# Two buffer rings resized, identity tiles kept split, and the second layer begun earlier

## The edit

The ring of raw tiles grows from 4 to 8, the ring of split tiles shrinks from 8 to 6; the splits run 4 tiles ahead of TensorE instead of 6. The start alternates quads of samples 0 and 1, and four quads precede the first tile (three of them transposed by then), where eight did; the other twelve of the first group are spread over its tiles. In group 0 the two halves of the first product of the weight alternate in another order of stages. Low-rank tiles are interleaved with the last tiles of the stage before them. All tiles with the identity added are among the 60 kept split, so `add_identity` (L944) runs only in the first half of group 0. On VectorE a tile step now does the rests of the first layer and its mask ahead of the rest of a weight tile. The loop over groups is written out on every engine.

```diff
-W_SLOTS = 8
-RAW_SLOTS = 4
+W_SLOTS = 6
+RAW_SLOTS = 8
-AHEAD = 6
-SP_AHEAD = 7
+AHEAD = 4
+LEFT_AHEAD = 6
+SP_AHEAD = 5
 FIRST_STAGES = [
-    ("A11", "B", B11, SIDE0, True), ("A12", "B", B21, SIDE1, False),
-    ("A11", "B", B12, None, True), ("A12", "B", B22, None, False), "L12", "L11",
+    ("A11", "B", B11, SIDE0, True), ("A11", "B", B12, None, True), ("A12", "B", B21, SIDE1, True),
+    ("A12", "B", B22, None, True), "L12", "L11",
...
+KEPT = ([n for n, entry in enumerate(TILES) if is_identity_tile(entry) or entry[0] == "gated"]
+        + [n for n in range(16) if n in (0, 1, 2, 3, 6, 9, 12, 14)]
+        + [n for n, entry in enumerate(TILES) if n >= 32 and entry[0] != "gated" and not is_identity_tile(entry)
+           and entry[8] not in (1, 4) and n % 2 == 0])
...
+def is_split_tile(g, n):
+    if g == 0:
+        return n < N_FIRST // 2 or not is_identity_tile(FIRST_TILES[n])
+    return not is_identity_tile(TILES[n]) if g == 1 else n not in KEPT
...
-FIRST_QUAD_STEPS = [4, 10, 15, 20, 25, 31, 37, 42, 48, 53, 59, 65, 71, 76, 82, 87, 93, 99, 107, 112, 117, 122, 127, 133]
+START_QUADS = 4
+FIRST_QUAD_STEPS = [-1, 3, 8, 13, 19, 24, 28, 33, 37, 42, 46, 50] + [int(50 + 5.4 * i) for i in range(1, 17)]
...
                 for n in range(n_tiles(g)):
                     for group, i, j in evictions_at(g, n, "ve"):
                         evict(group, i, j)
-                    if after is not None and is_diagonal(*after):
-                        add_identity(*after)
-                    if to is not None and is_split(*to):
-                        right_rests(*to)
+                    for group, q, h in halves_at(g, n, 3):
+                        if known(g, 0) and h == 1:
+                            act_head(group, q, 1)
+                        act_rests(group, q, h)
+                    for group, q in quads_at(g, n, 8):
+                        mask(group, q)
+                    for to in splits_at(g, n):
+                        right_rests(*to)
+                    for to in identities_at(g, n):
+                        add_identity(*to)
...
-            with pe.Fori(2, GROUPS - 1) as g:
+            for g in range(GROUPS):
+                if g == 2:
+                    pe.wait_ge(delta_ready, LAST_SPARE)
                 body(g)
-            body(GROUPS - 1)
```

More of the change, by code:

```diff
@@ L75, in tiles_of, with low_rank @@
     out = []
-    for stage in stages:
+    def low_rank(at, j):
+        half, source, first, starts = LOW_RANK[stages[at]]
+        out.append(("gated", half, source, first + j, 0, j, None, starts, at))
+    for at, stage in enumerate(stages):
         if isinstance(stage, str):
-            half, source, first, starts = LOW_RANK[stage]
-            out += [("gated", half, source, first + j, 0, j, None, starts, True) for j in range(2)]
+            if isinstance(stages[at - 1], str):
+                for j in range(2):
+                    low_rank(at, j)
             continue
@@ L84, in tiles_of @@
                 for k in (2 * pair, 2 * pair + 1):
-                    out.append((left, None, source, quarter, k, j, side, starts and k == 0, k == KH - 1))
+                    out.append((left, None, source, quarter, k, j, side, starts and k == 0, at))
+                if pair == KPAIRS - 1 and at + 1 < len(stages) and isinstance(stages[at + 1], str):
+                    low_rank(at + 1, j)
     return out
@@ L196, in build @@
         channels_loaded = sem("channels_loaded")
-        first_loaded = sem("first_loaded")
+        first_loaded = [sem(f"first_loaded{i}") for i in range(START_QUADS)]
         ids_loaded = sem("ids_loaded")
@@ L203, in build @@
         raw_loaded = [sem(f"raw_loaded{s}") for s in range(RAW_SLOTS)]
-        right_loaded = [sem(f"right_loaded{s}") for s in range(0, W_SLOTS, 2)]
-        right_stored = [sem(f"right_stored{s}") for s in range(0, W_SLOTS, 2)]
+        right_loaded = [sem(f"right_loaded{s}") for s in range(W_SLOTS)]
+        right_stored = [sem(f"right_stored{s}") for s in range(W_SLOTS)]
         build_loaded = [sem(f"build_loaded{s}") for s in range(2)]
@@ L266, in known @@
         def known(g, value):
-            return isinstance(g, int) and g == value
+            return g == value
         def is_last(g):
@@ L287, in is_split @@
         def is_split(g, n):
-            return known(g, 0) or known(g, 1) or n % 2 == 1
+            return is_split_tile(g, n)
+        all_tiles = [(g, n) for g in range(GROUPS) for n in range(n_tiles(g))]
+        all_splits = [at for at in all_tiles if is_split(*at)]
+        split_numbers = {at: i for i, at in enumerate(all_splits)}
+        all_stored = [(g, n) for g, n in all_splits
+                      if (g == 0 and n < N_FIRST // 2 and is_identity_tile(FIRST_TILES[n])) or (g == 1 and n in KEPT)]
@@ L303, in raw_loads, with slot_of @@
[L303 to L308, removed]
+            return split_no(g, n) // RAW_SLOTS + 1
+        def slot_of(g, n):
+            return tile_no(g, n) % W_SLOTS
+        right_load_counts, right_store_counts = {}, {}
+        for slot in range(W_SLOTS):
+            loads = [at for at in all_tiles if slot_of(*at) == slot and not is_split(*at)]
+            stores = [at for at in all_stored if slot_of(*at) == slot]
+            right_load_counts.update({at: i + 1 for i, at in enumerate(loads)})
+            right_store_counts.update({at: i + 1 for i, at in enumerate(stores)})
@@ L310, in is_diagonal, with wait_slot @@
+        def wait_slot(engine, g, n):
+            if tile_no(g, n) >= W_SLOTS:
+                before = all_tiles[tile_no(g, n) - W_SLOTS]
+                engine.wait_ge(w_used, tile_no(g, n) - W_SLOTS + 1)
+                if before in right_store_counts:
+                    engine.wait_ge(right_stored[slot_of(g, n)], DMA * right_store_counts[before])
         def is_diagonal(g, n):
-            left_, half, source, quarter, k, j, *_ = tiles(g)[n]
-            return source == "B" and quarter in (B11, B22) and k // (CHUNK // P) == j and is_split(g, n)
+            return is_split(g, n) and is_identity_tile(tiles(g)[n])
@@ L314, in diag_no @@
         def diag_no(g, n):
[L315 to L322, removed]
+            return sum(is_diagonal(*at) for at in all_tiles[:tile_no(g, n)])
@@ L334, in ends, with side_ends, last_tile_of, last_tile_of_slice @@
             return FIRST_ENDS if known(g, 0) else ENDS
[L336 to L340, removed]
+        def side_ends(g):
+            return FIRST_SIDE_ENDS if known(g, 0) else SIDE_ENDS
+        def last_tile_of(g, stage, j):
+            return max(n for n, entry in enumerate(tiles(g)) if entry[8] == stage and entry[5] == j)
+        def last_tile_of_slice(g, m):
+            starts = [start for _, _, start in slices(g)] + [n_tiles(g)]
+            return max(n for n in range(starts[m], starts[m + 1]) if tiles(g)[n][0] != "gated")
         def ends_before(g, engine):
@@ L382, in quads_at, with has_spare @@
             return out_
-        def turned_by_pe(g, q):
-            return isinstance(g, int) and (g < 2 or (g == 2 and QUADS * g + q < LAST_TURNED))
-        def pe_turns_at(g, n, offset):
-            return [(group, q) for group, q in quads_at(g, n, offset)
-                    if (known(g, 0) or known(g, 1)) and turned_by_pe(group, q)]
-        def ve_turns_at(g, n):
[L393 to L397, removed]
+        def has_spare(g, q):
+            return QUADS * g + q < LAST_SPARE
@@ new lines, in halves_at @@
+        def halves_at(g, n, offset):
+            return ([(group, q, h) for group, q in quads_at(g, n, offset) for h in range(HALVES)
+                     if h == 0 or has_spare(group, q)]
+                    + [(group, q, 1) for group, q in quads_at(g, n, offset + 2) if not has_spare(group, q)])
+        def pe_turns_at(g, n, offset):
+            if not (known(g, 0) or known(g, 1)):
+                return []
+            base = 0 if known(g, 0) else N_FIRST
+            return [(q // QUADS, q % QUADS) for q in range(START_QUADS - 1, LAST_TURNED)
+                    if pe_turning_step(q) + offset - base == n]
@@ new lines, in ve_turns_at @@
+        def ve_turns_at(g, n):
+            out_ = []
+            if not (known(g, 0) or known(g, 1)):
+                out_ += [(g, q, i) for q in range(1, QUADS, 2) for i, step in enumerate(turning_steps(q))
+                         if step - N == n]
+            if not known(g, 0) and not is_last(g):
+                out_ += [(g + 1, q, i) for q in range(1, QUADS, 2) for i, step in enumerate(turning_steps(q))
+                         if step == n and not (known(g, 1) and 2 * QUADS + q < LAST_TURNED)]
@@ L398, in ve_turns_at @@
             return out_
         def rows_free_at(g, n):
+            out_ = []
             if known(g, 0) or known(g, 1):
[L403 to L406, removed]
+                out_ += [(group, q) for group, q in pe_turns_at(g, n, 3 + SP_AHEAD) if q % CHUNKS == CHUNKS - 1
+                         and QUADS * group + q > 2 * CHUNKS + 3]
```

(99 more changed lines are left out.)

383 lines of the change are left out of this document (200 added, 183 removed).

## What the kernel has to compute

```python
SESSION_CHANNELS = [128, 160, 192, 224, 240, 248, 252, 128]

def layer0(x, session_ids, channel_counts, seq_lens, W_sess, b_sess, W2, b2):
    cmask = (jnp.arange(x.shape[1])[None, :] < channel_counts[:, None]).astype(x.dtype)
    xm = x * cmask[:, :, None]
    h = jnp.einsum('bct,bch->bht', xm, W_sess[session_ids]) + b_sess[session_ids][:, :, None]
    h = jax.nn.gelu(h, approximate=False)                       # 256 hidden
    out = jnp.einsum('bht,hs->bst', h, W2) + b2[None, :, None]
    tmask = (jnp.arange(x.shape[2])[None, :] < seq_lens[:, None]).astype(x.dtype)
    return out * tmask[:, None, :]

def layer1(x, language_ids, W, Wr, A, B):
    base = jnp.einsum('btd,od->bto', x, W)                      # 2048 x 2048
    logits = jnp.einsum('btd,ed->bte', x, Wr) + 5.0 * one_hot(language_ids, 8)[:, None, :]
    topw, topi = jax.lax.top_k(logits, 2)
    gates = sum over the two of one_hot(topi, 8) * softmax(topw)
    h = jnp.einsum('btd,erd->bter', x, A)                       # 8 experts, rank 16
    return base + 2.0 * jnp.einsum('bter,bte,eor->bto', h, gates, B)

x = x + layer0(x, ...)
x = x + layer1(x, ...)
```

## The kernel as it stood

| what | value |
|---|---|
| median of the timed runs | 1981.53 us |
| the profiled execution: time, span | 1980.44 us, 1978.6 us |
| TensorE busy | 1888.8 us, 95% |
| VectorE busy | 1561.8 us, 79% |
| ScalarE, GpSimd busy | 1038.2 us, 670.2 us |
| mean granted TensorE clock | 0.986 |
| TensorE busy from 0 to 50 us, granted clock | 32.56 us, 0.87 |
| TensorE busy from 50 to 100 us, granted clock | 43.46 us, 0.89 |
| TensorE busy in 800 to 1800 us | 195.01, 194.65, 195.03, 195.48 and 197.13 us of each 200 |
| loads of kept split tiles | 360 of 512 KB, median 5.0 us from issue to landing |
| loads of raw tiles of the weight | 320 of 256 KB, median 4.0 us |
| DMA, mean | 248 GB/s |

### Its profile

The page is one execution under the profiler, slowest core; times in us unless marked ns, Lnnn a source line. Parts: engine busy times, 40 slices in busy tenths (PEclk is TensorE's granted clock), DMA queues, the critical chain, the costliest instruction groups (busy, mean ns, idle before and its releaser), DMA issues. The chain is left out here.

```text
span 1978.6 us, 29323 instructions
## 1 busy us (share of the span) xinstructions
PE 1888.8 (95%) x8696; PEld 1545.9 (78%) x8696; DVE 1561.8 (79%) x2554; ACT 1038.2 (52%) x1805; POOL 670.2 (34%) x455
## 2 busy tenths in 40 slices
PE   6898899999999999999999999999999999999998
PEld 4776677877878888878888788878888788887887
DVE  7898898768676887888788797888878888887434
ACT  5565566656665456444564455544555445643331
POOL 4665665243221532226131352215322261223100
PEclk8899999999999999999999999999999999999999
DMA  3666877778798776786777777867767867768877
GB/s 137 242 227 236 287 267 245 250 267 283 259 306 292 248 254 209 254 275 203 257 248 242 260 215 243 268 229 247 248 203 263 277 212 249 233 235 272 271 264 257
DMA packets 173817, 491.55 MB, mean 248 GB/s; under 512 B 19794, under 2 KB 24018, under 8 KB 165330
## 3 DMA queue, kind: packets, MB, share of 16 engines
q1 hardware_dynamic: 173650, 489.52, 74.2%
HBM read 407.13 MB, written 82.31 MB: 247 GB/s over the span
## 5 line engine op out<-in xcount | busy, mean ns | idle before, releaser
L901 DVE TENSOR_TENSOR right<-raw,right 128x512 fp32r<-128x512 f32 x616 | 516.6, 844 | 319.4 <-ACT right L801 316.5
L1152 PE MATMUL main_ps<-right,left 128*128 128x512 f32 x1824 | 735.5, 403 | 17.3 <-DVE acc L983 11.5
L1154 PE MATMUL main_ps<-right,left 128*128 128x512 f32 x1824 | 717.1, 393 | 0.0
L1153 PE MATMUL main_ps<-right,left 128*128 128x512 f32 x1824 | 715.7, 392 | 0.0
L801 ACT CAST right<-raw 128x512 fp32r<-128x512 f32 x616 | 379.6, 620 | 509.6 <-PE main_ps L1154 308.7
L652 POOL TENSOR_TENSOR x_lo<-rows,x_hi 128x512 fp32r<-128x512 f32 x128 | 179.7, 1404 | 728.8 <-ACT x_hi L762 728.8
L1152 PEld LDWEIGHTS main_ps<-right,left 128*128 128x128 f32 x1824 | 344.8, 189 | 86.9 <-DVE acc L983 14.1
L1154 PEld LDWEIGHTS main_ps<-right,left 128*128 128x128 f32 x1824 | 344.4, 189 | 76.6
L1153 PEld LDWEIGHTS main_ps<-right,left 128*128 128x128 f32 x1824 | 345.9, 190 | 63.3
L657 POOL TENSOR_TENSOR rows<-rows,masked 128x512 f32<-128x512 f32 x128 | 195.0, 1523 | 366.4 <-DVE masked L936 366.4
L966 DVE STREAM_TRANSPOSE x1t<-rows 32x256 f32<-32x256 f32 x656 | 285.8, 436 | 10.6
(11 more groups left out here) (96 smaller groups left out, 2172.6 us busy)
## 6 DMA issues: line engine op xcount, KB each, us to landing
right<-right_kept SPq DMA_DIRECT2D x360, 512.0 KB, 5.0
raw<-w SPq DMA_DIRECT2D x320, 256.0 KB, 4.0
raw<-right_sums SPq DMA_DIRECT2D x256, 256.0 KB, 4.5
out<-acc SPq DMA_DIRECT2D x64, 512.0 KB, 7.9
rows<-x SPq DMA_DIRECT2D x31, 1024.0 KB, 7.3
right_kept<-right SPq DMA_DIRECT2D x60, 512.0 KB, 4.4
sums<-w SPq DMA_DIRECT2D x16, 1024.0 KB, 6.1
right_sums<-sums SPq DMA_DIRECT2D x16, 1024.0 KB, 5.5
```

Of the source, the lines that this page charges most:

```text
L901: return nc.vector.tensor_tensor(out_, whole, head.bitcast(F32), ALU.subtract)
L1152: nc.tensor.matmul(out_, left_hi, right_hi, start=start, stop=False, skip_group_check=resumed)
L1153: nc.tensor.matmul(out_, left_hi, right_lo, start=False, stop=False, skip_group_check=resumed)
L1154: return nc.tensor.matmul(out_, left_lo, right_hi, start=False, stop=stop, skip_group_check=resumed)
```

## A guess before measuring

TensorE was taken to bound the kernel, busy 1888.8 of 1978.6 us. From 1981.5, less 13 (start), less 12 (waits for first-layer rests), plus 3 (group 0), came about 1960 us, range 1946 to 1976.

## Timing with the edit

Run time stayed within half a per cent, up by 0.41%.

The change made the kernel slower, by 0.4%: 1990.55 us (median of six runs, 1983.09 to 1991.64) against 1981.16 us for the kernel before, timed beside it; the ratio is 1.0041, 95% interval 1.0025 to 1.0057. The profiled execution took 1991.36 us, with a span of 1989.2 us.

A forecast was written before the change was run, and what follows sets the result against it.

The forecast's parts named there:

- the earlier start: Before the second layer's first tile: four quads ahead instead of eight, worth about 13 us (58.8 - 34 - 12).
- waits for the first layer's rests: TensorE's waits, 19.5 us in the first 300 us and 15.3 from 300 to 800; 12 us expected from them.
- 3 us given back in group 0: Group 0 packs its quads closer, which was expected to cost 3 us.
- the steady part: Behind 800 us, TensorE at 97.5%, mostly waiting for evictions: no change expected, with 60 kept tiles and nearly the same traffic.
- the strongest way to slower: Kept tiles issued five tiles ahead instead of seven come late, and the time ends at 1995 us; slower had chance 0.08.
- the lead of five tiles: With six split slots a kept tile is issued five tiles ahead, about 10 us, instead of seven.
- 6 us of waits in each of six groups: Four kept tiles in a row open a group, so 0.7 us of waits for kept loads becomes this.
- splits only four ahead: In the slower case, splits running four tiles ahead add as much again as the late kept loads.
- The first tile: Second layer's first tile, at 58.81 us before, should come near 34 us with four quads ahead.
- A quad was priced at 3.5 us: TensorE's work per quad at the start: twelve matmuls at some 0.24 us and a transpose of 0.6.
- The four quads that move in among the tiles: Work moved from the start into group 0, some 12 us, subtracted from the start's gain.

## Looking back

### Why the prediction was wrong

The prediction was 1960 us with a range of 1946 to 1976; measured were 1990.55 us, against 1981.16 for the kernel before. The sum was: 13 us from the earlier start, 12 us from waits for the first layer's rests, 3 us given back in group 0, and nothing in groups 2 to 7. Two of these steps failed.

**The step that failed most is that nothing was expected in the steady part, "the kept tiles remain 60, the traffic nearly the same".** The main cause of the measured outcome is that the loads of kept split tiles come too late for TensorE. SyncE waits for the split of tile v before it issues the load of tile v+1, and the splits now run four tiles ahead of TensorE instead of six, so a kept load behind a split tile has a lead of five tiles instead of seven. At a group's start such loads stand behind the group's four stores of 512 KB. In the kernel before, the loads there (tiles 10 and 12) had 10.4 to 12.0 us of lead and landed after 7.0 to 10.2 us, in time. In the changed kernel the load of tile 9 had 7.6 to 8.5 us and landed after 10.0 to 11.1. TensorE's waits for kept loads from 620 us on rose from 0.7 to 38 us (15.6 at tile 9, the rest at other tiles, most of it near a group's end), and groups 2 to 7 took 1365.3 us instead of 1346.6. What shows it:

- The short lead: with the kept loads issued three tiles on instead of one (and the rings of 8 and 4 put back) these waits were 0.2 us, groups 2 to 7 took 1326.2 us, and the kernel 1958.96 us, ratio 0.9906 to the kernel before. With the rings put back alone the waits were 20.9 us, groups 2 to 7 took 1341.9 us and the kernel 1986.85, so the moment of issue by itself is worth 15.7 us there.
- The stores: with them issued eight tiles later and nothing else altered, tile 9's load landed after 4.3 us in group 4 instead of 10.3, groups 2 to 7 took 14.2 us less, and the kernel 1971.1 us.
- The place of the kept tile: with three of a group's first 16 kept tiles moved (1, 3 and 9 to 4, 8 and 10) the kernel took 1967.79 us and groups 2 to 7 took 19.6 us less. The load behind the stores, now tile 10's, landed as late as tile 9's had, after 10.1 to 10.3 us in groups 2 to 6, but it had 9.8 us of lead.
- The raw ring: with the ring of raw tiles alone put back from 8 to 4, tile 9's load had no more lead (7.3 to 7.9 us) but landed after 7.3 to 9.3 us, and groups 2 to 7 took 1343.5 us, 21.8 less than in the changed kernel and no more than before the change. The kernel still took 1989.76 us, because up to tile 256, where group 2 begins, it then needed 640.6 us instead of 623.9.

So the stall at tile 9 in its full size takes a short lead, the stores ahead of the load, and the slower transfers that came with the raw ring of 8. The run of eight kept loads over the group's boundary is not shown to be part of it: in group 4 its last load had landed 2.5 us before the first store was issued, and with the stores moved tile 9's load landed after 4.3 us behind that same run. Later stores, moved tiles and smaller raw rings leave 20.9 to 24.1 us of waits for kept loads from 620 us on, most of them at other tiles, and groups 2 to 7 at 1341.9 to 1351.1 us; only the earlier issue removes those too. With every other tile kept, 60 to a group instead of 64, the kernel took 1966.48 us, hardly less than with 64 and three of them moved. The count was misread in the prediction (64, not 60), but it isn't what costs.

The Trainium skill, page "DMA: Bandwidth & Descriptors", section "Queues, rings and completion order", says that a ring's descriptors are consumed in order, and that a transfer's semaphore increment lands only after every earlier write of the same DMA engine. The trace agrees: a load right behind the stores landed after 10.3 us, and after 4.3 us when they were issued later; the median of all kept loads was 5.4.

The prediction did name late kept loads as the strongest way to slower, and gave this a chance of 8%. It had the lead of five tiles right, but for another reason, the ring of six split slots: with eight slots tile 9's load came no sooner. Its 6 us of waits in each of six groups are close to the 38 us measured, but the stated end of 1995 us does not follow from its terms: 36 us for the kept loads and as much again for splits only four ahead give 1960 + 72 = 2032 us. The waits for splits did not come in groups 2 to 7, and the start lost more than was forecast, so that 1995 is near the measured 1990.55 us is luck. It held the median landing of 5.0 us against a lead of some 10 us. What decides is the landing at a fixed place of each group (up to 11.6 us in the kernel before, 12.6 after, over all kept loads), and the lead at that place, 7.6 us.

**The start was a step that failed too, in its size.** The first tile was forecast near 34 us and came at 38.7 (58.8 before), with 4.65 us more of waiting because the second quad belongs to the second sample and its weights weren't there. A quad was priced at 3.5 us of TensorE's time; the four took 20.2 us, 5.0 each: its matmuls began 0.43 us apart from 7.9 to 19.3 us and from 26.4 to 29.6 us, and about 0.23 us apart in most of the rest, where the price took 0.24 throughout. The four quads that move in among the tiles were put at 12 us, though four times 3.5 is 14. TensorE's busy time from the first tile to tile 136 rose by 11.9 us (from 297.8 to 309.7), so the 12 held. But the 3 us that group 0 was to give back were more: that stretch took 344.1 us, before 321.7, and of these 22.4 us 10.5 are idle time. The idle time from the first tile to tile 48 rose from 4.3 to 16.3 us, while VectorE was busy 116.8 of 128.4 us. These waits were for rests of weight tiles (5.3 us), for ScalarE's activation ahead of a transpose into its bank (4.3), and for evictions (3.5 and 1.2). At tile 136 the kernel was 2.3 us behind the one before. That VectorE's and ScalarE's order in group 0 is the cause is argued from the waits and was not tested by a run.

**Waits for the first layer's rests: the mechanism held.** They were 47.4 us before (39.1 and 8.3), and 3.0 after. It pays where nothing takes their place: group 1 had 10.9 us of them and took 241.1 us instead of 251.5, which is 10.4 of the 12 us. From tile 48 to tile 136 it did not pay: 18.9 us of them went, and waits for evictions (7.4), kept loads (7.1) and one of ScalarE's steps that writes `x1t` (4.3) came. In groups 2 to 7 the waits for evictions at the group boundary (17.5 us) went as well, which had not been forecast, and with the kept loads in time this part of the kernel is 20.4 us shorter than before (1326.2 against 1346.6).

Left open: why the transfers behind the stores are slower with a raw ring of 8. From 9 to 15 us behind the start of group 4 the DMA moved 270 GB/s in the changed kernel and 356 with the raw ring alone at 4, though the same loads and stores are issued in the same order. In the same stretch the two kernels with a raw ring of 8 and other tiles kept moved 317 and 335 GB/s, and the two with the rings of 8 and 4 put back 369 and 373. That ring of 8 is worth 16.7 us up to tile 256, so its gain and its loss nearly cancel: 1990.55 and 1989.76 us, ratios 1.0041 and 1.0051. Not run either: the splits six tiles ahead again with the rest of the change kept.

### What to carry to other kernels

A ring's depth isn't the lead of its loads: read the lead as the time from the issue in the queue to the moment when the consumer comes to the tile, and see what the issuing engine waits for before it issues. Hold it against the slowest landing at the place where stores stand ahead of loads in the queue, not against the median. When an engine's lookahead is cut (here six tiles to four), whatever hangs behind its semaphore, here the load queue, gets the shorter lookahead too. And compare kernels stage by stage: a change that gains 17 us early and loses 22 us later looks, by the total, as if it did nothing.

### What the runs showed of the hardware that was not expected

A load of 512 KB that landed after 5.4 us in the median took 10.3 us right behind four stores of 512 KB, 7.1 us when issued earlier with two of the four stores behind it, and 4.3 us with the stores issued eight tiles later, while the core's DMA moved 248 and 255 GB/s on average before and after the change. With the stores eight tiles later the loss at tile 9 vanished, though every byte was still moved.

The rate behind the stores depended on something else as well. With a ring of eight raw tiles the DMA moved 270 GB/s from 9 to 15 us behind the start of group 4, and with the raw ring alone put back to four 356 GB/s, its engines busy all the time in both. In that stretch of group 4 a packet of 4 KB took 272 ns on average in the one and 194 ns in the other. What in the larger ring does this is not known.
